# DLRM interaction tower on one core: preparing the gathered rows two units ahead, and behind the normalisation

## Chip, cores and metric

The kernel runs on 1 core of one Trainium2 chip. The metric is the device time of that core in microseconds (us), lower is better.

## What is computed

The reference gathers 26 embedding rows of 64 numbers for each of 2048 samples and sends them, with a dense input of 256 numbers, through an interaction layer and a small network:

```
e = stack([tbl_f[ids[:, f]] for f in 26 tables])             # (2048, 26, 64)
x = layer_norm(dense @ Wd.T) * gd + bd                       # (2048, 128)
y = layer_norm(e @ Ws.T) * gs + bs                           # (2048, 26, 128), one norm per gathered row
y = layer_norm(einsum('bne,pn->bep', y, Wsi)) * gsi + bsi    # (2048, 128, 32), one norm per sample and e
T = concat([x, y])                                           # 33 items of 128 per sample
Z = T @ T.T, lower triangle -> 528 numbers
z = (layer_norm(Zflat @ Wl.T) * gl + bl) * (arange < 384)
h = relu(concat([z, dense]) @ W_top1 + b1); h = relu(h @ W_top2 + b2); out = h @ W_top3
```

## The kernel before

The program is written engine by engine, each with its own list of instructions in a fixed order, tied together by semaphores. The work is cut into **units** of 32 samples (64 units). Eight units make a **pass** (256 samples, 8 passes); the place of a unit in its pass is its **slot**, 0 to 7. Each engine's `body(i, par)` writes the eight slots of pass `i` one after the other. Four units make a half (128 samples), whose 26 tiles of 128 gathered rows lie in one of two buffers, `rows[0]` and `rows[1]`; GpSimd (POOL) fills them with one indirect DMA for each tile (L389), and a buffer may be filled again when `rows_scaled` says that its rows are used up. The 26 tiles are split over the four units of a half as 8, 6, 6 and 6 (`GROUPS`), so `v = 0` marks the unit with 8 tiles.

For a gathered row the norm needs the variance of `row @ Ws.T`. It comes from a quadratic form, in these steps (the "row preparation" of a unit):

- TensorE transposes the tiles (`transposes`, L410), ScalarE copies them out (`turn_copy`, L663), TensorE multiplies by the Gram matrix (`gram_mm`, L418).
- VectorE multiplies by the rows (L851) and adds up (L854), both in `gram_reduce`.
- ScalarE takes the square root (`row_std_f`, L669).
- VectorE inverts it (L860) and scales the rows (L863), both in `scale_rows`.

The prepared rows of unit u+1 go into `u_mm` (L442), and ScalarE copies the result (`u_copy_f`). In slot u itself TensorE then makes y (`y_mm`, L456 and L459), ScalarE squares it (`y_square`, L686), VectorE sums (`y_reduce`, L870), ScalarE takes the root (`y_std_f`, L692), VectorE inverts and multiplies (`normalise`, L874 and L877), and TensorE makes the 64 small products of the items (`z_mm`, L470), which ScalarE copies into `pairs` at the start of the next slot (`z_copy`, L698).

When the eight units of a pass are in `pairs`, SyncE (SP) writes them to memory in another order and reads them back (`repack`: 4 DMAs of L362, then 14 of L366 and 2 of L370). ScalarE waits for that at the head of slot 3 of the next pass (`packed_high_f`, L713). What follows is the **head** of the earlier passes: `o_mm` in five pieces over slots 5 to 7 of the next pass (L485), `ov_mm` (L494) in slot 7, and one pass later `h1_mm` (L510) in slots 0 to 3, `h2_mm` (L519) in slots 3 and 4, `yo_mm` (L526) in slot 4. Tables named `head_early` and `head_late` say on each engine which piece stands at which of two places in a slot. Four of these pieces matter below, because TensorE waits in a slot for what ScalarE does in `head_late` of the same slot:

- slot 3: `h2_mm(0)` waits for `h1_act(3)` (L729)
- slot 4: `yo_mm` waits for `h2_act` (L734)
- slot 6: the last three of the twelve products of the fourth piece of `o_mm` wait for `o_square(1)` (L717 and L719)
- slot 7: `ov_mm` waits for `o_square(3)` (L717)

In passes 0 and 1 a `prepare_slot` adds the x part and the preparation of the weights to some slots. In slot 6 of pass 0 ScalarE scales a weight there (L767).

Of the kernel before, what the change touches and what calls it, by code (L numbers as in the profile page):

```python
# [60 lines left out]
def build_program(nc, table, ids, dense, size_c, base_c, eye, mask13, sel_p, sel_q,  # L61
# [9 lines left out]
    with ExitStack() as ctx:  # L71
# [185 lines left out]
        def wait(eng, s, value):  # L257

            if not isinstance(value, int) or value > 0:
                eng.wait_ge(s, value)  # L260
# [13 lines left out]
        def at_end(i):  # L274
            return isinstance(i, int) and i == PASSES - 1

        def at_start(i):
            return isinstance(i, int) and i == 0
# [10 lines left out]
        def prepares(i):  # L289
            return isinstance(i, int) and i < 2  # L290
# [5 lines left out]
        def head_slots(i, per_slot, s):  # L296

            for back, step in per_slot.get(s, ()):
                j = i - back
                if not isinstance(j, int) or 0 <= j < PASSES:  # L300
                    step(j)
# [100 lines left out]
        def _(pe):  # L402
            def transposes(q, k_par, v):

                lo, hi = GROUPS[v]
                n = (hi - lo) // 2
                wait(pe, gram_prod, q)
                for m in range(n):
                    src = rows[k_par][:, lo + 2 * m:lo + 2 * m + 2, :].rearrange("p a d -> p (a d)")
                    ins = nc.tensor.transpose(front_ps[:, m * P:(m + 1) * P], src, eye_sb[:])  # L410
                ins.then_inc(turned, 1)

            def gram_mm(q, v):

                lo, hi = GROUPS[v]
                pe.wait_ge(turned_sb, q + 1)
                for m in range((hi - lo) // 2):
                    ins = nc.tensor.matmul(front_ps[:, m * P:(m + 1) * P], rows_t[:, m * P:(m + 1) * P], gram[:],  # L418
                                           start=True, stop=True)
                ins.then_inc(gram_done, 1)  # L420
# [186 lines left out]
            def body(i, par):  # L607
                for s in range(SLOTS):
                    u = 8 * i + s
                    ahead = not (at_end(i) and s >= 5)  # L610
                    y_mm(u, s % 2)
                    if ahead:
                        v, h = (s + 3) % 4, (s + 3) // 4
                        pe.wait_ge(gathered[h % 2][v], (i + 1 + h // 2) * 16 * (GROUPS[v][1] - GROUPS[v][0]))
                        transposes(u + 3, h % 2, v)
                    if not (at_end(i) and s == SLOTS - 1):
                        u_mm(u + 1, (s + 1) % 4)
                    head_slots(i, head_early(par), s)
                    if prepares(i):
                        prepare_slot(u)  # L620
                    if ahead:
                        gram_mm(u + 3, v)
                    head_slots(i, head_late(par), s)
                    z_mm(u, s % 2)

# [13 lines left out]
            def first_group(v):  # L639
                pe.wait_ge(gathered[0][v], 16 * (GROUPS[v][1] - GROUPS[v][0]))  # L640
                transposes(v, 0, v)
                gram_mm(v, v)
# [5 lines left out]
            pe.wait_ge(prep, 16)  # L648
            u_mm(0, 0)
            x_sum_mm(0)  # L650
            first_group(2)

            passes(pe, body)
            head_rest(lambda par: (head_early(par), head_late(par)))
# [3 lines left out]
        def _(act):  # L658
            def turn_copy(q, v):
                n = (GROUPS[v][1] - GROUPS[v][0]) // 2 * P  # L660
                act.wait_ge(turned, q + 1)
                wait(act, gram_done, q)
                nc.scalar.activation(rows_t[:, 0:n], front_ps[:, 0:n], ACT.Copy).then_inc(turned_sb, 1)  # L663

            def row_std_f(q, v):
                n = GROUPS[v][1] - GROUPS[v][0]
                act.wait_ge(gram_sum, q + 1)
                wait(act, row_invd, q)
                nc.scalar.activation(row_std[:, 0:n], row_var[:, 0:n], ACT.Sqrt, bias=eps_sb[:],  # L669
                                     scale=1.0 / E_DIM).then_inc(row_stdd, 1)  # L670
# [6 lines left out]
            def put_x(u, par, i, h, v):  # L677
                wait(act, z_done, u - 1)
                src = x_t[:, bass.ds(i * BODY, BODY)].rearrange("p (j h v g) -> p h v j g", j=4, h=2, v=4)[:, h, v]
                nc.scalar.activation(items[par][:, :, 0].rearrange("p (j g) -> p j g", j=4), src,  # L680
                                     ACT.Copy).then_inc(x_put, 1)

            def y_square(u):
                act.wait_ge(y_done, u + 1)
                wait(act, y_summed, u)
                nc.scalar.activation(y_sq[:].rearrange("p b q -> p (b q)"),  # L686
                                     y_ps[:].rearrange("p a n -> p (a n)"), ACT.Square).then_inc(y_squared, 1)

            def y_std_f(u):
                act.wait_ge(y_summed, u + 1)  # L690
                wait(act, y_invd, u)
                nc.scalar.activation(y_std[:], y_sum[:], ACT.Sqrt, bias=eps_sb[:],  # L692
                                     scale=1.0 / PROJ).then_inc(y_stdd, 1)
# [81 lines left out]
            def body(i, par):  # L775
                for s in range(SLOTS):
                    u = 8 * i + s
                    split = not (at_end(i) and s >= 6)
                    head_slots(i, head_early, s)
                    if prepares(i) and u - 1 in x_slots:  # L780
                        x_std_f(x_slots[u - 1])
                    if not (at_start(i) and s == 0):
                        z_copy(u - 1, par if s else 1 - par, (s - 1) % 8)
                    put_x(u, s % 2, i, s // 4, s % 4)
                    if split:
                        row_std_f(u + 2, (s + 2) % 4)
                    y_square(u)
                    if not (at_end(i) and s >= 5):
                        turn_copy(u + 3, (s + 3) % 4)
                    if not (at_end(i) and s == SLOTS - 1):  # L790
                        u_copy_f(u + 1, 1 - s % 2)
                    y_std_f(u)
                    head_slots(i, head_late, s)
                    if prepares(i):
                        prepare_slot(u)
# [36 lines left out]
            row_std_f(1, 1)  # L832
            u_copy_f(0, 0)
            x_sum_copy(0)
            turn_copy(2, 2)
            act.wait_ge(w_in[5], 3 * 16)
            passes(act, body)
            z_copy(UNITS * BLOCKS - 1, 1, 7)
# [4 lines left out]
        def _(dve):  # L843
            V = nc.vector

            def gram_reduce(q, k_par, v):
                lo, hi = GROUPS[v]
                n = hi - lo
                pr = prod[:, 0:n * D_SPARSE].rearrange("p (t d) -> p t d", d=D_SPARSE)
                dve.wait_ge(gram_done, q + 1)  # L850
                V.tensor_tensor(pr, front_ps[:, 0:n * D_SPARSE].rearrange("p (t d) -> p t d", d=D_SPARSE),  # L851
                                rows[k_par][:, lo:hi, :], ALU.mult).then_inc(gram_prod, 1)
                dve.wait_ge(gram_prod, q + 1)
                V.tensor_reduce(out=row_var[:, 0:n], in_=pr, axis=AX, op=ALU.add).then_inc(gram_sum, 1)  # L854

            def scale_rows(q, k_par, v):
                lo, hi = GROUPS[v]
                n = hi - lo
                dve.wait_ge(row_stdd, q + 1)
                V.reciprocal(row_inv[:, 0:n], row_std[:, 0:n]).then_inc(row_invd, 1)  # L860
                dve.wait_ge(row_invd, q + 1)
                wait(dve, u_done, q - (2 if v < 3 else 3))
                V.tensor_tensor(rows_n[:, lo:hi, :], rows[k_par][:, lo:hi, :],  # L863
                                row_inv[:, 0:n].unsqueeze(2).to_broadcast([P, n, D_SPARSE]),
                                ALU.mult).then_inc(rows_scaled, 1)
# [106 lines left out]
            def body(i, par):  # L972
                for s in range(SLOTS):
                    u = 8 * i + s
                    split = not (at_end(i) and s >= 6)
                    h, v = (s + 2) // 4 % 2, (s + 2) % 4
                    if split:
                        gram_reduce(u + 2, h, v)
                        scale_rows(u + 2, h, v)
                    head_slots(i, head_early, s)  # L980
                    if prepares(i) and u - 1 in x_slots:
                        x_norm(x_slots[u - 1])
                    y_reduce(u)
                    normalise(u, s % 2)
                    head_slots(i, head_late, s)
                    if prepares(i):
                        prepare_slot(u)
# [183 lines left out]
```

## Time and profile before

| | |
|---|---|
| time, median of 3 runs | 642.12 us (638.62 to 643.46) |
| the profiled execution | 643.24 us, of which the span from the first to the last instruction is 641.4 us |
| PE (matmul) busy | 531.4 us, 83% of the span |
| POOL busy | 409.3 us, 64% |
| DVE busy | 369.1 us, 58% |
| ACT busy | 284.0 us, 44% |
| mean granted TensorE clock | 0.936 of full speed |

The busy shares are means over the whole span; matmuls overlap, so a busy PE is not a PE at its peak. No engine is busy all the time. What limits the time is read from who waits for whom, in the rows below.

### The profile page before, as it was taken

What the parts mean: (1) busy time and instruction counts of PE and PEld (TensorE: products, weight loads), DVE (VectorE), ACT (ScalarE), POOL (GpSimd) and SP (SyncE); (2) the same over time, 40 slices, a digit from 0 to 9 for tenths busy, and PEclk for the clock granted to TensorE, in tenths of its full rate; (3) what the DMA queues carried; (4) which work ended last, traced back from release to release, by engine and by line L of the source; (5) the groups of instructions that cost most, each with busy time, mean ns of one, the idle gap of its engine ahead of it and who ended that gap; (6) DMA issues with size and microseconds to landing.
All of it is one profiled execution on the core that took longest, in us unless ns stands there. A gap on an engine that the chain in (4) does not pass through costs nothing.

```text
span 641.4 us, 17562 instructions
## 1 busy us (share of the span) xinstructions
PE 531.4 (83%) x7251; PEld 399.9 (62%) x7251; DVE 369.1 (58%) x577; ACT 284.0 (44%) x632; POOL 409.3 (64%) x436
## 2 busy tenths in 40 slices
PE   3368778885998799889989998889898998897387
PEld 2246554563766578667757776568675876676275
DVE  7337765665776467656665767366845676553020
ACT  1223745534554455435634555355435554452121
POOL 4777777777777777777777777777777777200000
PEclk9668989896999899899989999989998999999879
DMA  7412211421142112421152115211421142003100
GB/s 199 162 24 61 60 28 26 115 65 26 25 111 59 36 29 63 96 47 29 28 125 53 29 27 121 58 25 29 111 67 26 29 98 74 20 2 89 38 0 1
DMA packets 61770, 37.04 MB, mean 58 GB/s; under 512 B 45569, under 2 KB 53633, under 8 KB 61441
## 3 DMA queue, kind: packets, MB, share of 16 engines
q1 hardware_dynamic: 48386, 22.31, 12.8%
q0 software_dynamic: 13312, 13.66, 11.1%
q8 instruction: 59, 0.97, 0.6%
q14 instruction: 13, 0.11, 0.1%
HBM read 27.01 MB, written 8.92 MB: 56 GB/s over the span
## 4 chain that ended last, share of the span: by engine, by line
PE 38%; SPq 21%; DMA 13%; POOL 10%; issue 6%; ACT 6%; DVE 5%; ACTq 0%; POOLq 0%
SPq L366 16%; POOL rows L389 10%; PE head_ps L485 9%; DMA spill<-pair_mem 6%; DMA packed<-spill 6%; PE head_ps L519 5%; PE u_ps L442 5%; PE z_ps L470 4%; SPq L362 4%; PE y_ps L459 4%; PE front_ps L410 2%; DVE y_sum L870 2%; PE front_ps L418 2%; PE y_ps L456 2%; ACT y_sq L686 2%
## 5 line engine op out<-in xcount | busy, mean ns | idle before, releaser
L389 POOL DMA_INDIRECT rows<-in_table,idx x416 | 405.3, 974 | 134.5 <-issue 121.4
L870 DVE TENSOR_REDUCE y_sum<-y_sq 128x32 f32<-128x1024 f32 x64 | 77.6, 1213 | 23.3 <-ACT y_sq L686 21.8
L442 PE MATMUL u_ps<-pat,rows_n 128*64 128x192 f32 (+4 forms) x1024 | 85.2, 311 | 0.0
L442 PEld LDWEIGHTS u_ps<-pat,rows_n 128*64 128x64 f32 x1024 | 72.1, 143 | 12.6 <-issue 10.4
L877 DVE TENSOR_TENSOR items<-y_ps,y_inv 128x1024 f32<-128x1024 f32 x64 | 78.4, 1224 | 2.6
L410 PEld LDWEIGHTS front_ps<-eye_sb,rows 128*128 128x128 f32 x208 | 23.4, 150 | 90.5 <-DMA rows<-in_table,idx 58.6
L860 DVE RECIPROCAL row_inv<-row_std 128x8 f32<-128x8 f32 (+1 forms) x64 | 12.4, 194 | 112.7 <-ACT row_std L669 112.7
L418 PE MATMUL front_ps<-gram,rows_t 128*128 128x128 f32 x416 | 61.5, 289 | 18.5 <-ACT rows_t L663 18.5
L686 ACT ACTIVATE y_sq<-y_ps 128x1024 f32<-128x1024 f32 x64 | 65.4, 1022 | 20.7 <-PE y_ps L459 20.4
L418 PEld LDWEIGHTS front_ps<-gram,rows_t 128*128 128x128 f32 x416 | 56.4, 201 | 27.0 <-ACT rows_t L663 23.8
L698 ACT ACTIVATE pair_mem<-z_ps 128x272 f32<-128x272 f32 x64 | 40.6, 635 | 71.3 <-PE z_ps L470 68.7
L410 PE MATMUL front_ps<-eye_sb,rows 128*128 128x128 f32 x208 | 39.6, 308 | 38.3 <-DMA rows<-in_table,idx 36.7
L459 PE MATMUL y_ps<-u_sb,ws_g 64*128 64x512 f32 x256 | 69.2, 617 | 0.0
L470 PEld LDWEIGHTS z_ps<-items 128*32 128x32 f32 x4096 | 47.5, 111 | 31.2 <-DVE items L877 18.0
L470 PE MATMUL z_ps<-items 128*32 128x34 f32 x4096 | 56.6, 201 | 12.2 <-DVE items L877 11.9
L485 PE MATMUL head_ps<-packed_h,wl_h 128*128 128x256 f32 x160 | 49.6, 310 | 10.6 <-DVE packed_l L883 10.6
L874 DVE RECIPROCAL y_inv<-y_std 128x32 f32<-128x32 f32 x64 | 22.6, 353 | 50.3 <-ACT y_std L692 50.3
L675 ACT ACTIVATE u_sb<-u_ps 128x512 f32<-128x512 f32 x64 | 38.3, 599 | 24.6 <-PE u_ps L442 24.1
L510 PE MATMUL head_ps<-head_mem,w_sb 128*128 128x256 f32 x192 | 47.8, 387 | 1.6 <-DVE head_mem L900 1.6
L851 DVE TENSOR_TENSOR prod<-front_ps,rows 128x512 f32<-128x512 f32 (+1 forms) x64 | 37.1, 580 | 18.2 <-PE front_ps L418 18.0
L485 PE MATMUL head_ps<-packed_l,wl_h 128*128 128x256 f32 x160 | 46.1, 288 | 0.0
L485 PE MATMUL head_ps<-packed_h,wl_l 128*128 128x256 f32 x160 | 46.1, 288 | 0.0
(122 smaller groups left out, 727.7 us busy)
## 6 DMA issues: line engine op xcount, KB each, us to landing
spill<-pair_mem SPq DMA_DIRECT2D x32, 272.0 KB
rows<-in_table,idx POOLq DMA_INDIRECT x416
dense_mem<-in_dense SPq DMA_DIRECT2D x4, 512.0 KB, 4.7
dense_mem<-in_dense SPq DMA_DIRECT2D x8, 256.0 KB, 3.6
head_mem<-in_wl SPq DMA_DIRECT2D x1, 1280.0 KB
w_sb<-in_w SPq DMA_DIRECT2D x1, 1280.0 KB, 6.9
packed<-spill SPq DMA_DIRECT2D x8, 124.0 KB
packed<-spill SPq DMA_DIRECT2D x8, 108.0 KB
```

The source lines that it names most:

```text
L366: sp.dma_start(packed[row0:row0 + PROJ - p0, step0:step0 + nq, :], spill[par, 1 + q0:1 + q0 + nq, p0:PROJ].rearrange("q p n -> p q n")).th ...
L389: pool.indirect_dma_start(rows[h][:, t, :], None, table, bass.IndirectOffsetOnAxis(ap=idx[h][:, t:t + 1], axis=0)).then_inc(gathered[h][v] ...
L410: ins = nc.tensor.transpose(front_ps[:, m * P:(m + 1) * P], src, eye_sb[:])
L418: ins = nc.tensor.matmul(front_ps[:, m * P:(m + 1) * P], rows_t[:, m * P:(m + 1) * P], gram[:], start=True, stop=True)
L442: ins = nc.tensor.matmul(u_ps[64 * x:64 * x + 64, par, (lo - b0) * PROJ:(hi - b0) * PROJ], rows_n[:, ch * CHUNK_TILES + t, :], pat[:, t, l ...
L459: ins = nc.tensor.matmul(y_ps[:, x, :], ws_g[part, :], u_sb[par][part, :], start=False, stop=True)
L470: ins = nc.tensor.matmul(z_ps[32 * j:32 * j + 32, g * ITEMS:(g + 1) * ITEMS], t[:, 1:1 + PROJ], t, start=True, stop=True)
L485: ins = nc.tensor.matmul(head_ps[:, place(c), :], w[:, st, c * P:(c + 1) * P], x[:, st, :], start=(st == 0 and m == 0), stop=(st == LAST a ...
L510: ins = nc.tensor.matmul(head_ps[:, place(c), :], w1_sb[:, m, c * P:(c + 1) * P], x, start=(n == 0), stop=(n == Z_CH + D_CH - 1))
L686: nc.scalar.activation(y_sq[:].rearrange("p b q -> p (b q)"), y_ps[:].rearrange("p a n -> p (a n)"), ACT.Square).then_inc(y_squared, 1)
L870: V.tensor_reduce(out=y_sum[:], in_=y_sq[:], axis=AX, op=ALU.add).then_inc(y_summed, 1)
L877: V.tensor_tensor(items[par][:, :, 1:1 + PROJ], y_ps[:].rearrange("p a (b q) -> p (a b) q", q=PROJ), y_inv[:].unsqueeze(2).to_broadcast([P ...
```

## The change

The row preparation of a unit moves. TensorE transposes and multiplies the rows of unit u+2 in slot u, where before these were the rows of unit u+3. VectorE multiplies, sums and scales the rows of unit u+2 in the same slot u as before, but behind `y_reduce(u)` and `normalise(u)` in place of ahead of them. On ScalarE the square root of the rows (`row_std_f`) moves from ahead of `y_square(u)` to behind `y_std_f(u)`, and so ahead of `head_late`. Ahead of the first pass the third group of rows is no longer prepared. No instruction is added or removed over the whole run.

```
 # TensorE, body
-                    ahead = not (at_end(i) and s >= 5)
+                    ahead = not (at_end(i) and s >= 6)
                     y_mm(u, s % 2)
                     if ahead:
-                        v, h = (s + 3) % 4, (s + 3) // 4
+                        v, h = (s + 2) % 4, (s + 2) // 4
                         pe.wait_ge(gathered[h % 2][v], (i + 1 + h // 2) * 16 * (GROUPS[v][1] - GROUPS[v][0]))
-                        transposes(u + 3, h % 2, v)
+                        transposes(u + 2, h % 2, v)
                     if not (at_end(i) and s == SLOTS - 1):
                         u_mm(u + 1, (s + 1) % 4)
                     head_slots(i, head_early(par), s)
                     if prepares(i):
                         prepare_slot(u)
                     if ahead:
-                        gram_mm(u + 3, v)
+                        gram_mm(u + 2, v)
                     head_slots(i, head_late(par), s)
                     z_mm(u, s % 2)
 # TensorE, ahead of the passes
-            first_group(2)
 # ScalarE, body
                     put_x(u, s % 2, i, s // 4, s % 4)
+                    y_square(u)
                     if split:
-                        row_std_f(u + 2, (s + 2) % 4)
-                    y_square(u)
-                    if not (at_end(i) and s >= 5):
-                        turn_copy(u + 3, (s + 3) % 4)
+                        turn_copy(u + 2, (s + 2) % 4)
                     if not (at_end(i) and s == SLOTS - 1):
                         u_copy_f(u + 1, 1 - s % 2)
                     y_std_f(u)
+                    if split:
+                        row_std_f(u + 2, (s + 2) % 4)
                     head_slots(i, head_late, s)
 # ScalarE, ahead of the passes
-            turn_copy(2, 2)
 # VectorE, body
-                    if split:
-                        gram_reduce(u + 2, h, v)
-                        scale_rows(u + 2, h, v)
                     head_slots(i, head_early, s)
                     if prepares(i) and u - 1 in x_slots:
                         x_norm(x_slots[u - 1])
                     y_reduce(u)
                     normalise(u, s % 2)
+                    if split:
+                        gram_reduce(u + 2, h, v)
+                        scale_rows(u + 2, h, v)
                     head_slots(i, head_late, s)
```

## Rows read from the trace of the kernel before

**Rows 1.** The page, chain of work that ended last: its shares by line.

```profile
SPq L366 16%; POOL rows L389 10%; PE head_ps L485 9%; DMA spill<-pair_mem 6%; DMA packed<-spill 6%; PE head_ps L519 5%; PE u_ps L442 5%; PE z_ps L470 4%; SPq L362 4%; PE y_ps L459 4%; PE front_ps L410 2%; DVE y_sum L870 2%; PE front_ps L418
```

**Rows 2.** The chain in order of time (start us, us, what): slot 3, passes 3 and 4.

```profile
283.33 1.23 DVE y_sum L870
...
350.93 1.23 DVE y_sum L870
```

**Rows 3.** Waits by releaser: total us, times, longest us.

```profile
ACT packed_h L713 <- DMA packed<-spill: 51.1, 8, 10.4
...
POOL rows L389 <- DVE rows_n L863: 0.6, 2, 0.3
```

**Rows 4.** Timeline of POOL (start us, us, instruction): where two halves following each other begin.

```profile
280.22 0.21 POOL L384 COPY idx<-idx_all 128x26 int32 x1
...
313.51 0.55 POOL L384 COPY idx<-idx_all 128x26 int32 x1
```

**Rows 5.** Timelines of PE, ACT and DVE, slot 3 of pass 3; brackets: idle before, releaser.

```profile
276.58 0.77 PE L470 MATMUL z_ps<-items 128*32 128x34 f32 x64
...
281.27 0.42 ACT L713 ACTIVATE packed_h<-packed 128x256 fp32r<-128x256 f32 x1 [5.64 <-DMA packed<-spill]
281.59 0.61 ACT L698 ACTIVATE pair_mem<-z_ps 128x272 f32<-128x272 f32 x1
...
282.10 0.29 ACT L669 ACTIVATE row_std<-row_var,eps_sb 128x6 f32<-128x6 f32 x1
...
284.81 0.46 ACT L729 ACTIVATE head_mem<-head_ps,b1f 128x256 f32<-128x256 f32 x1
...
285.32 3.32 PE L519 MATMUL head_ps<-head_mem,w_sb 128*128 128x256 f32 x8 [0.65 <-ACT head_mem L729]
...
285.32 1.22 DVE L877 TENSOR_TENSOR items<-y_ps,y_inv 128x1024 f32<-128x1024 f32 x1
...
286.80 0.55 DVE L851 TENSOR_TENSOR prod<-front_ps,rows 128x384 f32<-128x384 f32 x1
287.38 0.55 DVE L854 TENSOR_REDUCE row_var<-prod 128x6 f32<-128x384 f32 x1
```

**Rows 6.** The same timelines, slot 4 of that pass.

```profile
294.04 1.22 DVE L877 TENSOR_TENSOR items<-y_ps,y_inv 128x1024 f32<-128x1024 f32 x1
...
294.56 0.84 ACT L734 ACTIVATE head_mem<-head_ps,b_sb 128x256 f32<-128x256 f32 x2 [0.94 <-PE head_ps L519]
...
295.45 0.81 PE L526 MATMUL head_ps<-head_mem,w_sb 128*1 128x256 f32 x3 [0.26 <-ACT head_mem L734]
```

**Rows 7.** The same timelines, slots 5 (its sum over 8 tiles), 6 and 7.

```profile
303.58 0.69 DVE L854 TENSOR_REDUCE row_var<-prod 128x8 f32<-128x512 f32 x1
...
308.85 0.38 ACT L717 ACTIVATE head_mem<-head_ps 128x256 f32<-128x256 f32 x1
...
309.34 1.23 DVE L877 TENSOR_TENSOR items<-y_ps,y_inv 128x1024 f32<-128x1024 f32 x1
...
311.56 0.77 PE L470 MATMUL z_ps<-items 128*32 128x34 f32 x64
...
316.71 1.22 DVE L877 TENSOR_TENSOR items<-y_ps,y_inv 128x1024 f32<-128x1024 f32 x1
...
317.43 1.13 PE L494 MATMUL head_ps<-head_mem,ones_sb 128*128 128x256 f32 x4
```

**Rows 8.** Four stretches: length, busy us of PE, PEld, DVE, ACT, POOL, then granted clock, DMA.

```profile
259.00:262.00 3.00, 0.79 (x4) 0.00 (x0) 2.60 (x5) 1.81 (x4) 2.17 (x3) 0.99 0.50 120
262.00:265.00 3.00, 2.91 (x17) 2.58 (x19) 0.60 (x1) 0.60 (x1) 2.39 (x3) 0.50 0.24 40
158.40:160.00 1.60, 0.00 (x0) 0.00 (x0) 1.55 (x3) 0.00 (x0) 1.21 (x2) 1.00 0.11 21
160.00:163.00 3.00, 2.15 (x71) 1.28 (x72) 2.97 (x5) 0.71 (x2) 2.69 (x2) 1.00 0.11 22
```

**Rows 9.** Timeline of ACT, slot 6 of pass 0.

```profile
103.46 3.17 ACT L767 ACTIVATE head_mem<-head_mem,fac 128x512 f32<-128x512 f32 x5 [4.54 <-PE head_ps L591]
```

More of the change, by code:

```diff
@@ L609, in body @@
                     u = 8 * i + s
-                    ahead = not (at_end(i) and s >= 5)
+                    ahead = not (at_end(i) and s >= 6)
                     y_mm(u, s % 2)
                     if ahead:
-                        v, h = (s + 3) % 4, (s + 3) // 4
+                        v, h = (s + 2) % 4, (s + 2) // 4
                         pe.wait_ge(gathered[h % 2][v], (i + 1 + h // 2) * 16 * (GROUPS[v][1] - GROUPS[v][0]))
-                        transposes(u + 3, h % 2, v)
+                        transposes(u + 2, h % 2, v)
                     if not (at_end(i) and s == SLOTS - 1):
@@ L621, in body @@
                     if ahead:
-                        gram_mm(u + 3, v)
+                        gram_mm(u + 2, v)
                     head_slots(i, head_late(par), s)
@@ L650, in _ @@
             x_sum_mm(0)
-            first_group(2)
             passes(pe, body)
@@ L784, in body @@
                     put_x(u, s % 2, i, s // 4, s % 4)
+                    y_square(u)
                     if split:
[L786 to L789, printed above, removed]
+                        turn_copy(u + 2, (s + 2) % 4)
                     if not (at_end(i) and s == SLOTS - 1):
@@ L792, in body @@
                     y_std_f(u)
+                    if split:
+                        row_std_f(u + 2, (s + 2) % 4)
                     head_slots(i, head_late, s)
@@ L834, in _ @@
             x_sum_copy(0)
-            turn_copy(2, 2)
             act.wait_ge(w_in[5], 3 * 16)
@@ L976, in body @@
                     h, v = (s + 2) // 4 % 2, (s + 2) % 4
-                    if split:
-                        gram_reduce(u + 2, h, v)
-                        scale_rows(u + 2, h, v)
                     head_slots(i, head_early, s)
@@ L984, in body @@
                     normalise(u, s % 2)
+                    if split:
+                        gram_reduce(u + 2, h, v)
+                        scale_rows(u + 2, h, v)
                     head_slots(i, head_late, s)
```

## Prediction

> **What bounds the kernel now.** I read the chain of work that ended last first. Its largest entry is SP's issuing of the repack, and with the two transfers beside it SP and its DMAs hold about a third of the span; gathers hold 10% [rows 1]. The table of waits says the same from the other side: ScalarE waits for the repacked data 8 times, 51.1 us in all, so in every pass and once in the tail [rows 3]. The period of a pass is read from the same step of two passes: 350.93 - 283.33 = 67.6 us [rows 2]. So there is a loop with nothing loose in it: the last `z_copy` of a pass starts the repack, the repack releases slot 3 of the next pass, slots 3 to 7 follow one another, and the last of them ends in the next `z_copy`. Slots 0 to 2 are not on it: they run while the repack is under way, and 5.64 us are still left in pass 3 when they are done [rows 5].
>
> A second loop is nearly as long. A half begins every 313.51 - 280.22 = 33.3 us on POOL, 66.6 us a pass, and POOL is held up by used buffers for 0.6 us in the whole run [rows 3, 4]. It is 1 us shorter than the first loop, so it is the first to be met if the first gets shorter, and is out of sight if that gets longer.
>
> **The change part by part.** Nothing is computed more or less often. What matters is order, on ScalarE above all. `row_std_f(u+2)` now stands behind `y_std_f(u)` and ahead of `head_late`, and it needs the sum of `gram_reduce(u+2)`, which VectorE now makes behind `normalise(u)`. So all that stands in ScalarE's `head_late` waits for VectorE to finish `normalise(u)`, the product, the sum, and for the root itself. Counted from the end of `normalise` with 6 tiles: the product starts 0.03 later and the sum 0.58 after it (287.38 - 286.80), the sum takes 0.55, the root begins 0.04 later and takes 0.29, together 1.5 us [rows 5]. With 8 tiles the sum takes 0.69 in place of 0.55 and the product as much longer, 1.8 us [rows 5, 7]. Queued behind the root on ScalarE are the four pieces that TensorE waits for in the same slot. I follow each to the TensorE instruction that it releases.
>
> Slot 3: `normalise` ends at 285.32 + 1.22 = 286.54. The root no longer stands between the repack and `y_square`, which brings all this 0.2 forward, to 286.35. The root ends at 287.85, `h1_act(3)` 0.46 later at 288.3, and `h2_mm(0)`, which started at 285.32 already waiting for that very step (0.65), starts there: +3.0 us [rows 5].
>
> Slot 4: `normalise` ends at 295.26, the root at 296.75, `h2_act` takes 0.84 and ends at 297.6; `yo_mm` started at 295.45: +2.1 us. ScalarE had waited 0.94 for TensorE at that point, which is the cover that is used up first [rows 6].
>
> Slot 6: `normalise` ends at 310.57, the unit prepared there is now one of 8 tiles, the root ends at 312.35, and the square and copy of `o_square(1)`, two steps like the 0.38 at 308.85, at 313.1. The last three products of that piece I place 0.55 ahead of `z_mm`, at 311.0: +2.1 us. Here the cover was larger, since `o_square(1)` began at 308.85 [rows 7].
>
> Slot 7: `normalise` ends at 317.93, the root at 319.4, `o_square(3)` 0.38 later at 319.8; `ov_mm` started at 317.43: +2.4 us [rows 7].
>
> These four follow one another on the loop: +9.6 us. The unit of 8 tiles moves from slots 1 and 5 to slots 2 and 6, where other work or the new wait covers it, which I put at -0.3 in slot 5. Delays in slots 0 to 2 are covered by the 5.64 us that ScalarE waits there; without that cover the two `h1_act` of these slots would cost up to 1.5 us each. That leaves +9.3 us a pass.
>
> On top of it comes TensorE's clock. The new waits leave TensorE idle for some 2.0 us in slot 6 and 2.4 us in slots 4 and 7. After 2.2 us of idleness in 259 to 262 (busy 0.79 of 3.00) the granted clock was 0.50, which is 1.2 GHz, for the next 3 us; after 1.6 us in 158.4 to 160 it stayed at 1.00 [rows 8]. Three microseconds at 0.50 cost at most 1.5 us and at least nothing, where waits of other engines hide it. I take 0.9 for each of the three, nearer the row of 262, since what follows each wait is TensorE's own work up to the next `y_square`: +2.8 us. By the Trainium skill (TensorE: Matmul & The Clock Gate, What's actually happening) the gate passes half the pulses by default and only activity releases it; by that alone each of the three stretches would be slow and the sum would go to its upper end. The trace agrees in the stretch of 262 and not in that of 160 [rows 8].
>
> So a full pass takes about 67.6 + 12.1 = 79.7 us. Passes 2 to 6 have all four pieces: 5 x 12.1 = 60.5. Pass 1 has only slots 6 and 7: 4.5 + 1.8 = 6.3. In pass 7 slots 6 and 7 prepare no rows, so only slots 3 and 4 count: 5.1 + 0.9 = 6.0.
>
> Against this stands the beginning. There TensorE waits for gathers, and slot u now needs the group of unit u+2, one group earlier: 33.3 / 4 = 8.3 us [rows 4]. Of this ScalarE gives back up to 3.2 us in slot 6 of pass 0, because the weight scaling (3.17, until now released by TensorE alone) also stands behind the moved root [rows 9]. I take -5, between 0 and -8.3. The third group that is no longer prepared ahead of the passes is part of this. At the end the last gather has one slot less behind it, but the loop no longer runs at the pace of gathers, so nothing comes of that.
>
> Sum: 60.5 + 6.3 + 6.0 - 5 = +67.8 on a span of 641.4, 709.2 us; 1.84 us lie around the span in the profiled execution (643.24), so 711 us. That execution is 1.1 us above the median of the runs shown, which is nothing against the sum. Without the clock: 46.5 + 4.5 + 5.1 - 5 = +51, 694 us. With 1.5 us a fall: 69 + 7.5 + 6.6 - 5 = +78, 721 us; with the beginning at its ends, 691 to 726.
>
> The forecast needs ScalarE not to pass a waiting instruction. It shows in slot 3: `z_mm` had ended at 277.35, yet its copy stood behind the repack until 281.59 [rows 5]. The Trainium skill says the same as a rule against this change (TensorE: Matmul & The Clock Gate, Architectural detail: the array is 16× 32×32, not 1× 128×128): ScalarE's and VectorE's queues are strictly first in, first out. The trace agrees, with those 4.2 us.
>
> **The rivals.** *Only slots 3 and 4 lose.* `o_square` had the most cover in slot 6, and if `normalise` comes earlier in slots 6 and 7 than I think, because VectorE has nothing ahead of it, their waits vanish: 6 x 5.1 = 31, less 5, 26 on top: 669 us. Against it: in these slots `y_reduce` starts as soon as `y_square` has ended, so VectorE's earlier work is not what holds it.
>
> *Faster.* If gathers are the bound, 66.6 of 67.6 us speak for it [rows 2, 4]. Then only the end counts: behind the last gather one slot less is left, 67.6 / 8 = 8 us or some less, 635 us. It decides as soon as the four pieces cost less than 1 us a pass, that is if TensorE finds other work in those waits. Against it: TensorE takes its list in order, and `h2_mm(0)` was waiting for `h1_act(3)` already [rows 5].
>
> *No change.* The head's delays stay inside the repack wait after all: 5.64 us a pass less 9.3 would have to be covered, which needs the repack to get shorter by as much. Nothing speaks for that; 643 us.
>
> *Still slower.* The delays of slots 0 to 2 outgrow their cover, 3 us a pass more in six passes: 729 us.
>
> **How the numbers follow.** Forecast (691 to 726) 0.77, only slots 3 and 4 0.09, faster 0.06, no change 0.03, still slower 0.05. The likeliest is 711 us. To leave out no more than 2 in 10 the range reaches from the rival at 669 to the upper bound: 668 to 726. A measurement of this kernel can tell about 1% from no change. Faster by over 1% 0.06, within 1% 0.04, slower by over 1% 0.90.
>
> **What the profile will show.** If I am right, TensorE's waits grow at L519 (about 3.7 us in each slot 3), at `yo_mm`, at `ov_mm` and, new, inside `o_mm`; ScalarE's root of the rows waits for VectorE in every slot; the period of a pass is 77 to 81 us; and POOL begins to wait for used buffers late in the run. If the period stays at 67 us, the loop through the repack is not the bound or the four pieces are not on it. If TensorE's clock doesn't fall in slots 4, 6 and 7, the time is nearer 694. A shorter repack would be the likeliest reason for less.

## The result and the profile after

The changed kernel takes 696.15 us (median of 4 runs, 694.89 to 698.54) against 640.73 us for the kernel before in the same runs: 1.0867 times as long, with an interval of 1.0809 to 1.0925. Its profiled execution takes 697.2 us with a span of 695.4, 54.0 more than before; the mean granted clock is 0.914. In the listing after, ScalarE's and VectorE's lines stand one or two numbers lower (`row_std_f` is L668, `packed_high_f` L712, `h1_act` L728, `h2_act` L733, the sum of a unit L868); TensorE's lines are unchanged.

The chain of work that ended last, by line, from the page of the kernel after:

```profile
SPq L366 14%; POOL rows L389 9%; DMA packed<-spill 5%; PE head_ps L485 5%; DMA spill<-pair_mem 5%; PE head_ps L519 5%; PE z_ps L470 4%; PE y_ps L459 4%; SPq L362 4%; DVE y_sum L868 4%; PE u_ps L442 3%; ACT y_sq L685 3%; DVE items L875 3%; DVE row_var L852 2%; DVE prod L849 2%
```

The repack leads as before [rows 1], so the loop is still the same one. New on the list are L852 and L849, the sum and the product of the moved row preparation, and L875, the last step of `normalise` ahead of them; `y_sum` has 4% in place of 2%. The period is read from the chain in order of time, slot 3 of passes 3 and 4 (start us, us, what):

```profile
291.83 1.23 DVE y_sum L868
...
368.52 1.23 DVE y_sum L868
```

That is 76.7 us, where it was 67.6 [rows 2]. Over the five periods from pass 2 to pass 7 the mean is (597.14 - 215.93) / 5 = 76.2 against (551.58 - 215.45) / 5 = 67.2 before: 9.0 us a pass more. Who waits for whom is in the waits by releaser of the kernel after (total us, times, longest us):

```profile
ACT row_std L668 <- DVE row_var L852: 185.9, 62, 7.1
...
ACT packed_h L712 <- DMA packed<-spill: 40.4, 8, 10.1
...
POOL idx L384 <- DVE rows_n L861: 29.1, 7, 8.1
...
PE head_ps L519 <- ACT head_mem L728: 21.6, 8, 3.7
...
PE head_ps L526 <- ACT head_mem L733: 15.6, 8, 2.3
PE head_ps L494 <- ACT head_mem L716: 14.7, 8, 2.2
...
PE head_ps L485 <- ACT head_mem L718: 8.0, 6, 1.3
```

The first row stands behind the last four: the root of the rows waits for VectorE in all 62 slots that prepare rows. The last four rows are the four pieces of the head, and each is a TensorE wait for ScalarE that is new or far longer than before (5.0, 3.4 and 1.9 us in all for L519, L526 and L494; none for L485 inside `o_mm`). ScalarE still waits for the repack 8 times [rows 3]. POOL now waits for used buffers 29.1 us, where it was 0.6 [rows 3]: gathers no longer set the pace. The same waits one by one, in the timelines of slots 3, 4, 6 and 7 of pass 3 of the kernel after (brackets: idle before, releaser):

```profile
289.95 0.42 ACT L712 ACTIVATE packed_h<-packed 128x256 fp32r<-128x256 f32 x1 [4.36 <-DMA packed<-spill]
...
293.82 1.22 DVE L875 TENSOR_TENSOR items<-y_ps,y_inv 128x1024 f32<-128x1024 f32 x1
294.96 0.55 DVE L849 TENSOR_TENSOR prod<-front_ps,rows 128x384 f32<-128x384 f32 x1
295.54 0.55 DVE L852 TENSOR_REDUCE row_var<-prod 128x6 f32<-128x384 f32 x1
...
296.13 0.30 ACT L668 ACTIVATE row_std<-row_var,eps_sb 128x6 f32<-128x6 f32 x1 [2.73 <-DVE row_var L852]
296.34 0.46 ACT L728 ACTIVATE head_mem<-head_ps,b1f 128x256 f32<-128x256 f32 x1
...
296.84 0.79 PE L519 MATMUL head_ps<-head_mem,w_sb 128*128 128x256 f32 x1 [3.68 <-ACT head_mem L728]
...
308.40 0.30 ACT L668 ACTIVATE row_std<-row_var,eps_sb 128x6 f32<-128x6 f32 x1 [2.79 <-DVE row_var L852]
308.61 0.82 ACT L733 ACTIVATE head_mem<-head_ps,b_sb 128x256 f32<-128x256 f32 x2
...
309.48 0.81 PE L526 MATMUL head_ps<-head_mem,w_sb 128*1 128x256 f32 x3 [2.29 <-ACT head_mem L733]
...
325.49 0.30 ACT L668 ACTIVATE row_std<-row_var,eps_sb 128x8 f32<-128x8 f32 x1 [3.07 <-DVE row_var L852]
...
326.38 0.39 PE L485 MATMUL head_ps<-packed_h,wl_h 128*128 128x256 f32 x1 [1.33 <-ACT head_mem L718]
...
334.40 0.30 ACT L668 ACTIVATE row_std<-row_var,eps_sb 128x6 f32<-128x6 f32 x1 [2.73 <-DVE row_var L852]
334.60 0.36 ACT L716 ACTIVATE head_mem<-head_ps 128x256 f32<-128x256 f32 x1
...
335.10 1.67 PE L494 MATMUL head_ps<-head_mem,ones_sb 128*128 128x256 f32 x4 [2.17 <-ACT head_mem L716]
```

Read slot 3 from the top: `normalise`, the product, the sum, the root, then `h1_act(3)`, and only then TensorE. What `h1_act(3)` itself needs, the product at TensorE's L510, was done at 289.72, 6.6 us before it starts. `h2_mm` starts 6.89 us behind the repack's arrival at 289.95, where it started 285.32 - 281.27 = 4.05 behind it [rows 5]. The other three slots show the same order: ScalarE waits 2.7 to 3.1 us for VectorE, and the head piece starts 0.2 us behind the start of the root.

What that makes of the slots is read from the starts of `y_sum`, slot 3 of pass 2 to slot 0 of pass 3, in VectorE's timeline of the kernel before:

```profile
215.45 1.22 DVE L870 TENSOR_REDUCE y_sum<-y_sq 128x32 f32<-128x1024 f32 x1
224.21 1.22 DVE L870 TENSOR_REDUCE y_sum<-y_sq 128x32 f32<-128x1024 f32 x1
231.75 1.22 DVE L870 TENSOR_REDUCE y_sum<-y_sq 128x32 f32<-128x1024 f32 x1 [0.70 <-ACT y_sq L686]
239.47 1.22 DVE L870 TENSOR_REDUCE y_sum<-y_sq 128x32 f32<-128x1024 f32 x1 [0.31 <-ACT y_sq L686]
246.85 1.22 DVE L870 TENSOR_REDUCE y_sum<-y_sq 128x32 f32<-128x1024 f32 x1
254.34 1.16 DVE L870 TENSOR_REDUCE y_sum<-y_sq 128x32 f32<-128x1024 f32 x1
```

and of the kernel after:

```profile
215.93 1.22 DVE L868 TENSOR_REDUCE y_sum<-y_sq 128x32 f32<-128x1024 f32 x1 [5.43 <-ACT y_sq L685]
228.47 1.22 DVE L868 TENSOR_REDUCE y_sum<-y_sq 128x32 f32<-128x1024 f32 x1 [6.16 <-ACT y_sq L685]
237.91 1.22 DVE L868 TENSOR_REDUCE y_sum<-y_sq 128x32 f32<-128x1024 f32 x1 [3.36 <-ACT y_sq L685]
245.31 1.22 DVE L868 TENSOR_REDUCE y_sum<-y_sq 128x32 f32<-128x1024 f32 x1 [1.93 <-ACT y_sq L685]
254.57 1.22 DVE L868 TENSOR_REDUCE y_sum<-y_sq 128x32 f32<-128x1024 f32 x1 [2.30 <-ACT y_sq L685]
265.26 1.22 DVE L868 TENSOR_REDUCE y_sum<-y_sq 128x32 f32<-128x1024 f32 x1 [2.94 <-ACT y_sq L685]
```

Slot by slot the differences are 12.54 - 8.76 = +3.8, 9.44 - 7.54 = +1.9, 7.40 - 7.72 = -0.3, 9.26 - 7.38 = +1.9 and 10.69 - 7.49 = +3.2. The loss sits in slots 3, 4, 6 and 7, and slot 5, which has no piece of the head behind the root that TensorE waits for, loses nothing.

TensorE's clock, in stretches of 3 us from the first instruction after a wait: slots 4, 6 and 7 of pass 3, and slot 4 of passes 4 and 7, of the kernel after (length, busy us of PE, PEld, DVE, ACT, POOL, granted clock, DMA share, GB/s):

```profile
309.48:312.48 3.00, 3.00 (x76) 1.73 (x77) 0.64 (x2) 1.13 (x4) 2.09 (x3) 1.00 0.14 22
385.51:388.51 3.00, 3.00 (x72) 2.11 (x74) 0.64 (x2) 1.07 (x3) 2.39 (x3) 0.71 0.18 29
...
326.38:329.38 3.00, 3.00 (x76) 1.87 (x76) 1.22 (x3) 1.54 (x5) 2.39 (x3) 1.00 0.14 25
335.10:338.10 3.00, 2.73 (x68) 1.83 (x68) 1.20 (x2) 0.94 (x3) 2.13 (x3) 0.57 0.13 22
...
614.18:617.18 3.00, 3.00 (x72) 2.01 (x74) 0.64 (x2) 1.07 (x3) 0.00 (x0) 0.71 0.02 5
```

The clock falls after the wait in slot 7 (0.52 to 0.76 in all of passes 1 to 6), in slot 4 only in some passes (0.67 to 0.71 in passes 4, 5 and 7; 1.00 in passes 2, 3 and 6), and in slot 6 never (1.00 in passes 1 to 6).

### The profile page after: what moved, and what is told of

Its sections match the earlier page's. It is cut to its first block, busy times and chain, and to the rows that moved or that the text cites. A ratio compares the mean times of both kernels' runs of the same rounds, so it can differ in the third digit from the quotient of the medians.

```text
span 695.4 us, 17554 instructions
## 1 busy us (share of the span) xinstructions
PE 545.7 (78%) x7251; PEld 404.6 (58%) x7251; DVE 372.3 (54%) x577; ACT 282.5 (41%) x632; POOL 410.6 (59%) x436
## 4 chain that ended last, share of the span: by engine, by line
PE 31%; SPq 20%; DVE 13%; DMA 11%; POOL 9%; ACT 9%; issue 7%; ACTq 0%; POOLq 0%
SPq L366 14%; POOL rows L389 9%; DMA packed<-spill 5%; PE head_ps L485 5%; DMA spill<-pair_mem 5%; PE head_ps L519 5%; PE z_ps L470 4%; PE y_ps L459 4%; SPq L362 4%; DVE y_sum L868 4%; PE u_ps L442 3%; ACT y_sq L685 3%; DVE items L875 3%; DVE row_var L852 2%; DVE prod L849 2%
## 5 line engine op out<-in xcount | busy, mean ns | idle before, releaser
L389 POOL DMA_INDIRECT rows<-in_table,idx x416 | 407.0, 978 | 134.4 <-issue 121.9
L868 DVE TENSOR_REDUCE y_sum<-y_sq 128x32 f32<-128x1024 f32 x64 | 78.0, 1219 | 172.9 <-ACT y_sq L685 172.9
L668 ACT ACTIVATE row_std<-row_var,eps_sb 128x8 f32<-128x8 f32 (+1 forms) x64 | 19.2, 300 | 191.5 <-DVE row_var L852 185.9
L442 PE MATMUL u_ps<-pat,rows_n 128*64 128x192 f32 (+4 forms) x1024 | 83.3, 307 | 0.4 <-DVE rows_n L861 0.3
L875 DVE TENSOR_TENSOR items<-y_ps,y_inv 128x1024 f32<-128x1024 f32 x64 | 78.4, 1224 | 2.6
L442 PEld LDWEIGHTS u_ps<-pat,rows_n 128*64 128x64 f32 x1024 | 70.5, 141 | 12.7 <-issue 11.6
L459 PE MATMUL y_ps<-u_sb,ws_g 64*128 64x512 f32 x256 | 75.1, 667 | 0.0
L470 PE MATMUL z_ps<-items 128*32 128x34 f32 x4096 | 59.9, 207 | 15.2 <-DVE items L875 14.3
L470 PEld LDWEIGHTS z_ps<-items 128*32 128x32 f32 x4096 | 50.3, 117 | 35.0 <-DVE items L875 21.8
L485 PE MATMUL head_ps<-packed_h,wl_h 128*128 128x256 f32 x160 | 49.9, 312 | 18.7 <-DVE packed_l L881 10.8
L519 PE MATMUL head_ps<-head_mem,w_sb 128*128 128x256 f32 x128 | 41.1, 480 | 21.6 <-ACT head_mem L728 21.6
L510 PE MATMUL head_ps<-head_mem,w_sb 128*128 128x256 f32 x192 | 47.8, 387 | 2.5 <-DVE head_mem L898 2.1
L849 DVE TENSOR_TENSOR prod<-front_ps,rows 128x512 f32<-128x512 f32 (+1 forms) x64 | 37.4, 585 | 20.1 <-PE front_ps L418 20.1
L519 PEld LDWEIGHTS head_ps<-head_mem,w_sb 128*128 128x128 f32 x128 | 29.6, 242 | 29.6 <-ACT head_mem L728 23.6
L485 PE MATMUL head_ps<-packed_h,wl_l 128*128 128x256 f32 x160 | 45.8, 286 | 0.0
```

The costliest lines, as they stand in the source:

```text
L389: pool.indirect_dma_start(rows[h][:, t, :], None, table, bass.IndirectOffsetOnAxis(ap=idx[h][:, t:t + 1], axis=0)).then_inc(gathered[h][v] ...
L442: ins = nc.tensor.matmul(u_ps[64 * x:64 * x + 64, par, (lo - b0) * PROJ:(hi - b0) * PROJ], rows_n[:, ch * CHUNK_TILES + t, :], pat[:, t, l ...
L459: ins = nc.tensor.matmul(y_ps[:, x, :], ws_g[part, :], u_sb[par][part, :], start=False, stop=True)
L470: ins = nc.tensor.matmul(z_ps[32 * j:32 * j + 32, g * ITEMS:(g + 1) * ITEMS], t[:, 1:1 + PROJ], t, start=True, stop=True)
L485: ins = nc.tensor.matmul(head_ps[:, place(c), :], w[:, st, c * P:(c + 1) * P], x[:, st, :], start=(st == 0 and m == 0), stop=(st == LAST a ...
L519: ins = nc.tensor.matmul(head_ps[:, place(c), :], w2_sb[:, m, c * P:(c + 1) * P], h1_sb[:, m, :], start=(m == 0), stop=(m == 3))
```

## The experiments

Three theories can explain +54 us.

- **A**, that of the prediction: ScalarE takes its list in order, the moved root waits there for VectorE, and the four late pieces of the head behind it are on the loop through the repack.
- **B**: the shorter look-ahead itself is at fault, because TensorE must transpose a unit's rows, wait for the copy and multiply, all in one slot.
- **C**: VectorE's order is at fault by itself, because the rows are scaled later, too late for the next `u_mm`.

**The root behind the late pieces, in every slot.** Everything else stays as in the kernel after.

```diff
                     y_std_f(u)
+                    head_slots(i, head_late, s)
                     if split:
                         row_std_f(u + 2, (s + 2) % 4)
-                    head_slots(i, head_late, s)
```

> The changed kernel, but ScalarE's root of the rows stands behind `head_late` in every slot. VectorE's new order and TensorE's look-ahead of two units stay. Theory A (the head's pieces on ScalarE wait behind the root, on the loop through the repack): the four waits vanish, `h2_mm(0)` starts about 4.0 us after the first `packed_high` again in place of 6.9, the period of a pass falls from 76.2 to 66 to 68 us, and the time to 634 to 646 us. Rival B (the shorter look-ahead costs, because in one slot TensorE must transpose, wait for the copy and multiply): the period stays above 73 us, 675 us or more. Rival C (VectorE's new order costs, because the rows are scaled too late for the next `u_mm`): the period stays there too, and TensorE's waits for scaled rows at L442, 0.3 us in all now, grow to several us a pass.

639.39 us (638.08 to 644.67), 0.9986 [0.9949, 1.0022] of the kernel before: nothing that can be told from no change. One exchange of two neighbours on ScalarE takes back the whole loss. The look-ahead is still two units and VectorE's order that of the kernel after, so neither B nor C makes the loss by itself. VectorE's new order is still half of the cause, since it is what the root waits for; the root ahead of the late pieces with VectorE's old order was not run. From the waits of this kernel:

```profile
ACT packed_h L712 <- DMA packed<-spill: 26.0, 5, 8.3
...
PE head_ps L519 <- ACT head_mem L728: 1.8, 3, 0.7
```

The late pieces are released in time again (`h2_mm` starts 3.86 us behind the repack's arrival), and ScalarE is held up by the repack 5 times in place of 8, so another bound is near. The chain of this kernel names it:

```profile
POOL rows L389 60%; PE head_ps L510 2%; SPq L366 2%; PE head_ps L485 2%; PE head_ps L519 1%; PE u_ps L442 1%; DMA rows<-in_table,idx 1%; PE z_ps L470 1%; PE y_ps L459 1%; DMA packed<-spill 1%; POOL idx L384 1%; DMA spill<-pair_mem 1%; SPq L362 0%; PE front_ps L410 0%; DVE items L875 0%
```

The gathers, 10% of the chain before [rows 1], are now 60% of it.

**The same in slots 3 and 4 alone, and in slots 6 and 7 alone.** The second is the same edit with `(6, 7)`.

```diff
                     y_std_f(u)
-                    if split:
+                    if split and s not in (3, 4):
                         row_std_f(u + 2, (s + 2) % 4)
                     head_slots(i, head_late, s)
+                    if split and s in (3, 4):
+                        row_std_f(u + 2, (s + 2) % 4)
```

> The changed kernel, with the root behind `head_late` in slots 3 and 4 alone. Theory A: slots 3 and 4 give back 3.3 and 1.8 us in passes 2 to 7, 6 x 5.1 = 31 us, so 662 to 670 us and a period of 71 us; slots 6 and 7 stay as long as they are (9.3 and 10.2 us). Rivals B and C: no part of the loss hangs on these two slots, 690 us or more.

> The changed kernel, with the root behind `head_late` in slots 6 and 7 alone. Theory A: these slots give back 1.9 and 3.1 us in passes 1 to 6, 6 x 5.0 = 30 us, so 662 to 671 us and a period of 71 us; `h2_mm(0)` still waits 3.7 us in slot 3. The rival of the prediction by which only slots 3 and 4 lose: 693 us or more. B and C: 690 us or more.

660.0 us (658.75 to 662.93), 1.0299 [1.0269, 1.0329], for slots 3 and 4; 674.36 us (671.08 to 675.77), 1.0515 [1.0495, 1.0535], for slots 6 and 7. Each takes away its own two waits and leaves the other two: TensorE's waits at L519 and L526 fall to 2.9 and 3.4 us with the first and stay at 19.3 and 15.6 with the second, and at L494 it is 14.7 with the first and 1.9 with the second. The times add up within the spread of their runs, 4 to 5 us. Slots 3 and 4 give back 696.15 - 660.0 = 36.2 us, slots 6 and 7 give back 21.8, together 58.0; all slots at once gave 56.8. So nothing shows that is left for slots 0, 1, 2 and 5, as far as the gathers, which held the kernel with all slots exchanged, let it be seen. Both missed the range expected of A: the first came out 2 us below it (662 to 670), the second 3 us above it (662 to 671), and both are far from the other theories' 690 and more. In the traces slots 3 to 7 of passes 2 to 6 take 41.65 and 44.37 us in place of 48.28: slots 3 and 4 were worth 6.6 us a pass and not 5.1, slots 6 and 7 were worth 3.9 and not 5.0.

**The repack's data needed later, the four waits kept.** In the kernel after, all three parts of `packed_high` and `packed_low` move from their places in slots 3 and 4 to behind `h2_act` at the end of slot 4. The part with ScalarE's tables:

```diff
-                          2: [(2, lambda j: h1_act(j, 1))], 3: [(1, lambda j: packed_high_f(j, 0))],
-                          4: [(1, lambda j: packed_high_f(j, 2))], 5: [(2, yo_copy)], 6: [(1, lambda j: o_square(j, 0))]}
+                          2: [(2, lambda j: h1_act(j, 1))], 5: [(2, yo_copy)], 6: [(1, lambda j: o_square(j, 0))]}
...
-                         3: [(2, lambda j: h1_act(j, 3)), (1, lambda j: packed_high_f(j, 1))], 4: [(2, h2_act)],
+                         3: [(2, lambda j: h1_act(j, 3))],
+                         4: [(2, h2_act)] + [(1, lambda j, part=part: packed_high_f(j, part)) for part in range(3)],
```

> The changed kernel, with the four waits as they are, but ScalarE takes up the repacked data later: the three pieces of `packed_high` stand in `head_late` of slot 4, behind `h2_act`, and VectorE's three pieces of `packed_low` in `head_late` of slot 4. So nothing in slot 3 waits for the repack. If the loop through the repack is the bound (theory A), slot 3 falls from 16.4 us to about 10, the slots add up to some 70 us a pass, and the time is 652 to 668 us although each of the four waits is still there. If the waits cost by themselves and the repack doesn't matter: 690 us or more. If gathers are the bound: 690 or more as well.

654.56 us (650.56 to 657.99), 1.0217 [1.0185, 1.0249]. From the waits of this kernel:

```profile
PE head_ps L526 <- ACT head_mem L733: 15.6, 8, 2.3
...
PE head_ps L519 <- ACT head_mem L728: 15.1, 8, 2.5
...
PE head_ps L494 <- ACT head_mem L716: 14.7, 8, 2.2
...
ACT packed_h L712 <- DMA packed<-spill: 7.5, 1, 7.5
```

TensorE still waits 15.6 + 15.1 + 14.7 us at these three lines and 7.9 inside `o_mm`, 53.3 in all where the kernel after has 59.9, and yet 41.6 us are gone. So most of the loss comes from the waits lying on the loop through the repack, and not from the waits as such: with slots 3 and 4 out of that loop, ScalarE waits for the repack once in place of 8 times. They are not free off it either: the period is (553.91 - 206.07) / 5 = 69.6 us, where the kernel before has 67.2, and 13 us of the loss are left.

**Both edits, and the second on the kernel before.** The first experiment and the fourth together, two units ahead; and the fourth alone on the kernel before, three units ahead.

```diff
-                    if split:
-                        row_std_f(u + 2, (s + 2) % 4)
                     head_slots(i, head_late, s)
+                    if split:
+                        row_std_f(u + 2, (s + 2) % 4)
...
+                         4: [(2, h2_act)] + [(1, lambda j, part=part: packed_high_f(j, part)) for part in range(3)],
```

> Two units ahead, with the root of the rows behind the late head pieces in every slot (as in the first experiment) and all three pieces of packed_high behind h2_act in slot 4. If the first experiment was left with the gathers as its bound (its last gathers ended near 569 us, POOL 66.6 us a pass), taking the wait for the repack off the early slots gives next to nothing in the passes: 630 to 640 us, the period of a pass 66 to 67. If instead the loop through the repack still set its pace, each pass gets shorter by a microsecond or more and the time is 625 to 632 us. If the order of rows at two units costs something besides the four waits, the time stays above 640 us.

> Three units ahead (the kernel before) with all three pieces of packed_high behind h2_act in slot 4 and nothing else changed. If the gathers, 66.6 us a pass, come next behind the loop through the repack, as the rows of before say, the period falls from 67.2 to 66.6 at most and the time is 634 to 642 us. What two units ahead gives by itself, where no late piece waits for the root, is the difference to the run beside this one: up to 8 us less there if one slot less stands behind the last gather (and the first gathers are needed one unit earlier), nothing if that was hidden anyway.

637.87 us (12 runs, 634.72 to 640.05), 0.9949 [0.992, 0.9978], for two units ahead; 640.1 us (12 runs, 638.8 to 643.05), 1.0005 [0.9984, 1.0026], for three. In both the repack holds up ScalarE once (8.0 and 7.5 us) and the period stays at some 67 us (halves of the same buffer begin on POOL 381.01 - 313.80 = 67.2 us apart with two units, 380.37 - 312.99 = 67.4 with three), so the fall to 66.6 that was expected did not come. What comes next behind the loop is the gathers: POOL waits for no used buffer in either kernel, and L389 holds 60% and 61% of their chains. They were nearer than the two halves of [rows 4] say, 33.3 us apart. The eighth half from 280.22 on begins in the kernel before at

```profile
516.97 0.22 POOL L384 COPY idx<-idx_all 128x26 int32 x1
```

so the mean is (516.97 - 280.22) / 7 = 33.8 us, 67.6 a pass, as long as the loop's 67.2. Neither of the two loops stood behind the other in the kernel before, and taking the repack's away gave nothing.

Set beside each other, the runs give what each edit is worth with and without the other. The exchange on ScalarE gives back 56.8 us where slot 3 needs the repack's data, and 654.56 - 637.87 = 16.7 us where it does not. The later repack gives back 41.6 us where the four waits are there, 639.39 - 637.87 = 1.5 us where the root stands behind them (less than the spread of the runs), and nothing in the kernel before.

What two units ahead gives shows at the end. The last gather starts (POOL's timeline) in the kernel before at

```profile
550.03 0.95 POOL L389 DMA_INDIRECT rows<-in_table,idx  x1 [0.30 <-issue]
```

in the kernel with three units and the later repack at

```profile
548.29 0.94 POOL L389 DMA_INDIRECT rows<-in_table,idx  x1 [0.30 <-issue]
```

in the one with two units and the root last in every slot at

```profile
552.85 1.23 POOL L389 DMA_INDIRECT rows<-in_table,idx  x1 [0.30 <-issue]
```

and in the one with two units and both edits at

```profile
548.61 0.94 POOL L389 DMA_INDIRECT rows<-in_table,idx  x1 [0.30 <-issue]
```

With three units 641.4 - 550.0 = 91.4 and 637.7 - 548.3 = 89.4 us of the span are left behind it, with two units 637.4 - 552.9 = 84.5 and 633.7 - 548.6 = 85.1 us. So the end is shorter with one slot less behind the last gather, by 4.3 us between the profiled executions of the two kernels with the later repack; between their medians it is 640.1 - 637.87 = 2.2 us. These two also differ in the order on VectorE and ScalarE, so that the missing slot is the reason is argued and not tested by itself. The kernel with both edits is the one that beats both kernels, if by half a per cent.

## Why the prediction was right, and where its sizes were off

The sign, the first loop and the four places were right. The sum was 13.8 us too high on the profiled execution (711 against 697.2). The result nearly meets the sum without the clock (694), but that is luck: the clock did fall, and terms missed in both directions make up for it. By its own terms:

- **The loop and ScalarE's order.** Shown by the exchange of two neighbours (all of the loss gone) and by the later repack (the waits stay, most of the loss gone). The Trainium skill's rule that ScalarE's and VectorE's queues are strictly first in, first out (TensorE: Matmul & The Clock Gate, Architectural detail: the array is 16× 32×32, not 1× 128×128) holds here: `h1_act(3)` needs nothing of the root, and starts only behind it, at 296.34. In the kernel with the root last it starts right behind `y_std_f`, 0.2 us after that step's start (279.06 for 278.83).
- **The second loop**, put at 66.6 us, 1 us shorter than the first, was read from a single pair of halves. Over seven halves it is 67.6, so there was no such distance. This changes nothing in the sum of a slower kernel, but it does in what a faster one could have gained.
- **The four waits**, expected at +3.0, +2.1, -0.3, +2.1 and +2.4 in slots 3 to 7, 9.3 in all. Without the clock they come to about +2.8 (6.89 - 4.05), +1.9, -0.3, +1.9 and +2.1 (the wait of 2.17), 8.4 in all. Each step was within 0.3.
- **TensorE's clock**, expected at three falls of 0.9, 2.8 a pass (three times 0.9 is 2.7): the term that was mis-sized most. The trace has a fall in slot 7 always, in slot 4 in half of the passes, in slot 6 never. In slot 6 `o_mm` had work up to 325, so TensorE waited 1.33 us there and not 2.0. In slot 4 a fall costs more than was taken: the slot takes 9.44 us where the clock stays at 1.00 and 10.75 to 10.84 where it falls, 1.4 us. Slots 3 to 7 (from `packed_high` to the last `z_copy`, means of passes 2 to 6) went from 38.23 to 48.28 us, +10.05; less 8.4, about 1.7 is left for the clock, part of it in slot 3, where the half clock lasts longer (in pass 2 the second 3 us behind the start of `h2_mm` have 0.60, before 0.91) and comes in pass 4 too, which had 1.00 before. The Trainium skill's rule that the default state is throttled and activity releases it (TensorE: Matmul & The Clock Gate, What's actually happening) was taken in the prediction to make all three slow. That step was the prediction's own: the trace bears it out in slot 7, in half of the passes in slot 4, and never in slot 6.
- **The repack**, taken as unchanged, got shorter: from the last `z_copy` to `packed_high` a mean of 29.05 us before and 27.94 after (passes 1 to 6), -1.1 a pass. The prediction named this as the likeliest reason for less. About half of it lies between SP's last issue of L362 and its first of L366, where SP waits for the spilled data (4.0 us before, 3.5 after). Why it got shorter was not tested.
- **Passes 2 to 6** therefore +45.1 in place of +60.5: per pass 0.9 less in the waits, 1.1 less in the clock, 1.1 in the repack, 15.5 us in five passes. **Pass 1** +1.8 in place of +6.3: its slots 3 to 7 take 3.2 more, and the repack 1.5 less.
- **The beginning**, expected at -5: slot 3 of pass 1 comes 1.3 earlier (147.43 for 148.71). The last `z_copy` of pass 0 comes 2.8 earlier (110.07 for 112.88), and the repack behind it took 35.35 us for 33.64. In the four kernels of the first three experiments and the later repack, all two units ahead, that `z_copy` comes at 108.28 to 108.69, 4.2 to 4.6 earlier than before, and in the first three of them the repack takes 33.4 to 33.5. So the term was about right. In the profiled execution of the kernel after the gathers themselves also run later (its second to fourth halves begin at 44.19, 78.05 and 111.39 for 43.08, 76.58 and 109.81 before), which can account for 1.1 to 1.6 us of what is missing; whether its other executions show more isn't known.
- **Pass 7 and the end**, expected at +6.0, came to +8.4. Slots 3 and 4 take 11.59 and 10.75 us, where the kernel before had 7.08 and 7.41. `h2_mm` runs at a clock of 0.50 in place of 1.00 there, which the prediction had at nothing for slot 3, and slot 5, which now prepares the last unit, takes 1.2 more.
- **Slots 0 to 2** were covered, as said: ScalarE still waits for the repack in every pass from 2 to 7, though in pass 4 only 0.60 us are left (0.60 to 5.34 us), and the two halves of the correction add up to the whole without slots 0, 1, 2 and 5.
- **The rivals.** Only slots 3 and 4 lose: with slots 3 and 4 put right, 3% is still lost, so slots 6 and 7 count. Faster: the gathers as the bound and a shorter end showed once the four waits were gone. It is worth 2 to 4 us, not 8. No change would have needed a repack shorter by as much as the delays; it got 1.1 us shorter. Still slower needed slots 0 to 2 to outgrow their cover, which they did not.
- **The signs.** TensorE's wait at L519 is 3.68 us in four of the passes 2 to 7 and 2.74 and 2.97 in the other two, the waits at `yo_mm`, `ov_mm` and inside `o_mm` came, and POOL waits for used buffers from 319 us on. The period, 76.2 to 76.7 us, stayed just under the 77 to 81 that were expected.

## What to carry to other kernels

An instruction that waits in an in-order queue passes its wait to everything behind it. When a step is moved, list what stands behind its new place on each engine, and ask who waits for that in the same stage. Such a delay counts where it lies on the loop that sets the period: look for another order of neighbours first, since here one exchange on ScalarE gave back 57 us, and expect the next bound (here the gathers, as long as the loop itself) to take what is gained beyond that. Measure such a bound over many turns: the two halves read here stood 33.3 us apart, where the mean was 33.8.

## What the runs showed of the hardware that was not expected

After nearly the same wait the granted clock can stay or fall: TensorE waited some 2.3 us in slot 4 of every full pass, and the clock of the next 3 us was 1.00 in passes 2, 3 and 6 and 0.67 to 0.71 in passes 4, 5 and 7. What decides between the two was not found. A mean granted clock says little of the time between kernels: the profiled execution with the later repack and the four waits had the highest, 0.966, and took 650.56 us, and that with both edits had 0.927 and took 635.46 us.
